# Softmax stage of a two-layer hybrid: mask and row minimum in one VectorE operation, the transposes split in two, and ScalarE's reads in another order

## The chip, the cores and the metric

The kernel runs on one core of one Trainium2 chip. A core has five engines that run side by side and meet only at semaphores: TensorE (PE in the profile; PEld is its loading of weights), VectorE (DVE), ScalarE (ACT), GpSimd (POOL) and SyncE (SP), which issues transfers. TensorE reads SBUF and writes PSUM; VectorE and ScalarE read and write both; GpSimd works on SBUF alone. The metric is the device time of one execution in microseconds (us). Three runs of the kernel before took 4517.3, 4521.35 and 4523.68 us; the median is 4521.35 us.

## The reference, cut to what matters

The program is eight residual stages over an array of 32 sequences x 256 positions x 128 features. The change touches the third of them alone, causal softmax attention with 16 heads of 64:

```python
# per sequence, x: 256 x 128
h = layernorm(x) * ln_w + ln_b
q = einsum(h, W_q) + b_q; k = einsum(h, W_k) + b_k; v = einsum(h, W_v) + b_v    # 16 heads of 64
scores = q @ k.T / sqrt(64)          # 256 x 256 for each head
scores = where(causal, scores, very_negative)
z = softmax(scores) @ v
x = x + z @ W_o + b_o
```

A row of scores needs its maximum over the columns that the causal mask leaves, exp(score - maximum), the sum of these, and the division. All of it is in fp32.

## The kernel before, in words

The stages follow one another, each in a block of its own. In the softmax stage (`softmax_attention`, L566) an item is one sequence; there are 32. The heads are taken two at a time: `PAIRS` is 8, g counts the pairs of an item and k counts pairs over all items. Because of the causal mask only three of the four 128 x 128 blocks of a head's scores are computed: columns 0 to 127 for the first tile of rows and 256 more for the second, together `SCORES` = 384 columns a head.

Each engine has one program in program order, written out by hand with semaphores: a loop over steps s, and in it a loop over the eight pairs. `pipelined` (L38) shifts the items against each other: while step s projects item s, it does the attention of item s-1 and the tail of item s-2. What one round g of that loop does on each engine sets the order of everything:

- PE (`step`, L828): `scores` of pair k, one use of the shared PSUM bank `ps_j`, `turn` of pair k-2, `values` of pair k-3, a second use of `ps_j`.
- `scores` (L788) writes one of two PSUM tiles `ps_s`. It first writes the mask there: two bf16 matmuls of an identity with `neg_mask_bf` (L796, 384 columns each), and then accumulates the four products of q and k on it (L800).
- DVE (`step`, L658): the reciprocal of pair k-1's sums (L669); in round 5 the residual add of item s-2 (L674), which empties `ps_j` of the output projection; the row maxima of pair k in two reductions with a minus sign (L682, L683); a read of v from `ps_j` (L649) if the round has one; and the copy of pair k-2's transposed probabilities from PSUM to SBUF (L690).
- ACT (`step`, L716): a read of `ps_j` (`read_j`, L701: x, or the q and the k of a pair, L713 and L714); the exponentials of pair k, four of them with their sums, from `ps_s` (L728); the copy of pair k-3's values (L737); the second read of `ps_j`.
- POOL (L632): four multiplications of pair k-1's exponentials with their reciprocals.
- `turn` (L803): six transposes of the probabilities of pair k-2 into the PSUM tile `ps_t` (L809). `values` (L812): probabilities times v of pair k-3 into `ps_z`.

The bank `ps_j` has one buffer and 15 uses an item, in the order of `J_USES` (L572): two a round. A use can only be written when the engine that reads the use before it has done so (`piece_ready` for q, k and v; `xt_ready` for x; `added` for the output projection, uses o0 and o1). So PE, ACT and DVE pass this bank to and fro:

```python
J_USES = ["x", "q0", "q1", "q2", "q3", "q4", "v0", "q5", "o0", "o1", "v1", "q6", "v2", "q7", "v3", None]
```

Round 0 thus has x and q0, round 1 q1 and q2, round 2 q3 and q4, round 3 v0 and q5, round 4 o0 and o1, round 5 v1 and q6, round 6 v2 and q7, round 7 v3 alone. The queues are in order: an engine that waits for one thing does nothing that stands behind it.

## Time and profile before

| what | value |
|---|---|
| median of three runs | 4521.35 us (4517.3 to 4523.68) |
| profiled execution, its own time | 4526.19 us |
| its span, first to last instruction | 4524.4 us, 156185 instructions |
| busy over the span | PE 3785.9 (84%), PEld 2730.2 (60%), DVE 3153.9 (70%), ACT 2281.5 (50%), POOL 1642.5 (36%) |
| softmax stage in the span | about 284 to 1539 us |
| 400 to 1400 us, all in that stage | PE 200.00 of each 200 us, granted clock 1.00, DVE 109 to 112, ACT 117 to 120, POOL 132 to 134 |

The profile is one execution of the program taken by the hardware's profiler. Rows of a timeline give the start in the span, the duration, the engine, the line of the kernel, the operation, output and inputs, the shape, and how many like instructions were merged into the row; in brackets how long the engine stood idle before, and what released it. Ends of matmuls are modelled, so a PE that is busy all the time need not be at its limit; the distance from one start to the next says more. Times of a timeline row have two decimals, so differences are good to 0.01 us.

### The profile page before, as it was taken

To read this page: it belongs to the slowest core of one execution; us is meant where nothing else is said; L and a number is where in the kernel's file an instruction comes from. 1 tells how busy PE (TensorE), PEld (TensorE's weight loads), DVE (VectorE), ACT (ScalarE), POOL (GpSimd) and SP (SyncE) were. 2 spreads that over 40 slices of the span, in tenths; PEclk is the share of its full clock that TensorE was granted. 3 is DMA by queue.
4 is the path that set the end of the run, shared out by engine and by line. 5 is a ranking of instruction groups with operands and counts; after the bars stand their busy time and mean duration, and the time that the engine had idled before them with its cause. 6 is when DMAs were issued, how large, how long until landed. Compare 5 with 4: busy or idle time off the path is not lost. (4 is left out here: it accounts for less than half of the span.)

```text
span 4524.4 us, 156185 instructions
## 1 busy us (share of the span) xinstructions
PE 3785.9 (84%) x55663; PEld 2730.2 (60%) x55663; DVE 3153.9 (70%) x10297; ACT 2281.5 (50%) x6822; POOL 1642.5 (36%) x2412
## 2 busy tenths in 40 slices
PE   5669999999999848988888888888888885677776
PEld 4646666666666535666666666666666664454454
DVE  5845555555555657998888888888888885555556
ACT  1336555555555435665565656555656551233331
POOL 1326666666666520222222222222222223333333
PEclk9979999999999989998898989899999996789896
DMA  4000000000000031122111211121122121000001
GB/s 97 0 0 1 1 0 0 0 0 0 0 0 1 9 66 28 32 41 44 41 37 35 44 41 39 32 44 41 30 42 44 41 44 51 2 0 0 0 0 38
DMA packets 344750, 109.36 MB, mean 24 GB/s; under 512 B 288184, under 2 KB 332752, under 8 KB 344144
## 3 DMA queue, kind: packets, MB, share of 16 engines
q1 hardware_dynamic: 336160, 97.34, 10.2%
q8 instruction: 389, 6.37, 0.6%
q10 hardware_dynamic: 7984, 3.87, 0.4%
q14 instruction: 217, 1.78, 0.1%
HBM read 53.96 MB, written 47.19 MB: 22 GB/s over the span
## 5 line engine op out<-in xcount | busy, mean ns | idle before, releaser
L632 POOL TENSOR_SCALAR soft_probs<-soft_probs,soft_inv 128x128 f32<-128x128 f32 (+1 forms) x1024 | 763.1, 763 | 416.6 <-DVE soft_inv L669 416.6
L1275 ACT COPY delta_featT<-delta_ps_f 128x512 f32<-128x512 f32 x1024 | 575.1, 616 | 577.2 <-PE delta_ps_f L1390 575.0
L1390 PE MATMUL delta_ps_f<-const_ident,delta_feat_k 128*128 128x128 f32 x2048 | 440.1, 298 | 241.7 <-issue 204.0
L728 ACT ACTIVATE soft_probs<-soft_ps_s,soft_neg_max 128x128 f32<-128x128 f32 (+1 forms) x1024 | 416.3, 421 | 304.8 <-DVE soft_neg_max L683 304.3
L1114 DVE SCALAR_TENSOR_TENSOR delta_feat_q<-delta_y_q 128x256 f32<-128x256 f32 x1024 | 472.9, 462 | 22.9 <-ACT delta_y_k L1301 22.8
L1121 DVE TENSOR_TENSOR delta_feat_k<-delta_y_k 128x256 f32<-128x256 f32 x1024 | 439.5, 429 | 0.0
L1213 DVE TENSOR_TENSOR delta_products<-delta_solved,delta_coeff 128x31 f32<-128x31 f32 (+15 forms) x992 | 355.8, 359 | 108.7 <-ACT delta_y_k L1301 55.4
L1390 PE MATMUL delta_ps_f<-const_ident,delta_feat_q 128*128 128x128 f32 x2048 | 411.8, 285 | 17.2 <-issue 17.2
L1390 PEld LDWEIGHTS delta_ps_f<-const_ident,delta_feat_k 128*128 128x128 f32 x2048 | 233.7, 145 | 315.1 <-issue 247.2
L1375 PE MATMUL delta_ps_j<-w_delta_qkvb,delta_hT 128*128 128x512 f32 x768 | 399.3, 630 | 0.5 <-ACT delta_hT L1292 0.5
L1211 DVE TENSOR_TENSOR delta_solved<-delta_solved,delta_products 128x31 f32<-128x31 f32 (+15 forms) x992 | 393.6, 397 | 3.5 <-PE delta_ps_f L1390 0.2
L1404 PE MATMUL delta_ps_g<-delta_featT 128*32 128x65 f32 x16384 | 357.2, 225 | 29.4 <-issue 23.1
L1404 PEld LDWEIGHTS delta_ps_g<-delta_featT 128*32 128x32 f32 x16384 | 264.0, 111 | 191.6 <-issue 146.9
L690 DVE COPY soft_probsT<-soft_ps_t 128x768 f32<-128x768 f32 x256 | 244.6, 956 | 95.2 <-PE soft_ps_t L809 95.2
L682 DVE TENSOR_REDUCE soft_neg_max<-soft_ps_s 128x2 f32<-128x256 f32 x256 | 108.5, 424 | 284.1 <-PE soft_ps_s L800 284.1
L1574 DVE TENSOR_TENSOR rot_sm<-rot_ps_s,const_causal 128x512 f32<-128x512 f32 x256 | 169.0, 681 | 168.4 <-PE rot_ps_s L1700 168.4
L1390 PEld LDWEIGHTS delta_ps_f<-const_ident,delta_feat_q 128*128 128x128 f32 x2048 | 269.2, 147 | 21.9 <-issue 21.8
L1044 POOL COPY delta_qk_kept<-delta_qk 128x512 f32<-128x512 f32 x64 | 43.1, 673 | 602.6 <-PE delta_ps_e L1439 578.2
L800 PE MATMUL soft_ps_s<-soft_kT,soft_qT 64*128 64x128 f32 (+1 forms) x2048 | 238.0, 351 | 0.0
L809 PEld LDWEIGHTS soft_ps_t<-const_ident,soft_probs 128*128 128x128 f32 x1536 | 181.4, 141 | 78.5 <-issue 59.3
L825 PE MATMUL soft_ps_z<-soft_probsT,soft_v 128*64 128x256 f32 (+1 forms) x2048 | 222.9, 339 | 0.6 <-ACT soft_zT L737 0.6
L1013 POOL TENSOR_TENSOR delta_o<-delta_o,delta_den 128x1024 f32<-128x1024 f32 x64 | 127.8, 1996 | 259.1 <-DVE delta_den L1142 259.1
(266 smaller groups left out, 8529.7 us busy)
## 6 DMA issues: line engine op xcount, KB each, us to landing
scratch_gram<-delta_gram SPq DMA_DIRECT2D x256, 68.0 KB, 4.3
delta_lanes<-scratch_gram SPq DMA_DIRECT2D x32, 544.0 KB, 4.3
scratch_solved<-delta_solved SPq DMA_DIRECT2D x32, 512.0 KB, 5.1
delta_inverse<-scratch_solved SPq DMA_DIRECT2D x256, 64.0 KB, 2.2
scratch_before<-residual SPq DMA_DIRECT2D x32, 128.0 KB, 1.8
residual<-scratch_before SPq DMA_DIRECT2D x8, 512.0 KB, 10.5
scratch_after<-residual SPq DMA_DIRECT2D x256, 16.0 KB, 1.4
residual<-scratch_after SPq DMA_DIRECT2D x32, 128.0 KB, 2.1
```

The source lines that it names most:

```text
L632: pool.tensor_scalar(probs[w][:, i, cols], probs[w][:, i, cols], inv[w][:, i, j:j + 1], None, ALU.mult).then_inc(probs_ready, 1)
L690: dve.tensor_copy(probsT[g % 2][:, :, :], halves(ps_t)[:, :, 0:SCORES]).then_inc(pt_ready, 1)
L728: mm = act.activation(probs[w][:, i, cols], halves(ps_s[g % 2])[:, i, cols], ACT.Exp, bias=neg_max[w][:, i, j:j + 1], accum_out=sums[w][:, ...
L800: mm = pe.matmul(dst[:, i, cols], q[rows, g, tile * P:(tile + 1) * P], key[rows, g, 0:(tile + 1) * P], start=False, stop=(tile == 1))
L1114: dve.scalar_tensor_tensor(out=feat["q"][:, unit % RING, :, :], in0=t[:, unit % HS, 2:2 + F].unsqueeze(1).broadcast_to([P, 2, F]), scalar=1.0,
L1121: dve.tensor_tensor(feat["k"][:, unit % RING, :, :], t[:, unit % HS, 2:2 + F].unsqueeze(1).broadcast_to([P, 2, F]), windows(t, unit % HS), ...
L1211: dve.tensor_tensor(out[:, 0:r, r:L], out[:, 0:r, r:L], part, ALU.add).then_inc(lane_done, 1)
L1213: dve.tensor_tensor(part, out[:, 0:r, j:r].broadcast_to([P, r, later]), coeff[:, j, r:L].unsqueeze(1).broadcast_to([P, r, later]), ALU.mul ...
L1275: act.copy(featT[i][:, :, :].rearrange("p n (c s) -> p c n s", c=2)[:, :, :, 0:L], ps_f[i][:, :].rearrange("p (c n s) -> p c n s", c=2, s= ...
L1375: mm = pe.matmul(dst[:, :], hT[:, g2 * P:(g2 + 1) * P], w_qkvb[:, HS * half:HS * (half + 1), at:at + E], start=True, stop=True)
L1390: mm = pe.transpose(ps_f[i][:, at:at + P], feat[n][:, unit % RING, half, :], const["ident"][:, :])
L1404: mm = pe.matmul(ps_g[n % 2][L * q:L * (q + 1), at:at + 2 * L + 1], keys[:, 0:L], keys[:, 0:2 * L + 1], start=(half == 0), stop=(half == 1))
```

## The change

It is all in the softmax stage. The sign of q is turned (its scale and bias become negative), so that the scores come out negative. The two mask matmuls in `scores` go. In place of the two maximum reductions there are four `tensor_tensor_reduce` operations a pair, one for each head and tile of rows: each reads scores from PSUM and the mask, now +1e30, from SBUF, writes their sum to `probs` in SBUF, and gives the minimum over the row. ScalarE's exponentials read these sums from SBUF, in place, with scale -1 and the minimum as bias; `ps_s` is then free when the four minima are done, no longer when the exponentials are. The six transposes of a pair are split: three stand where `turn` stood, and three behind the second use of `ps_j`, at the end of the round. The copy of transposed probabilities moves from the later part of DVE's round g (for pair k-2) to the beginning of the next one (for pair k-3). On ScalarE the second `read_j` now stands ahead of the copy of the values. In the setup, five small VectorE operations go, and the mask table is three times as wide (192 KB in place of 64 KB).

```diff
@@ vector: step
                 for g in range(PAIRS):
                     k = PAIRS * (s - 1) + g
+                    if alive(live, g, 3):
+                        dve.wait_ge(pt_turned, count(k - 3))
+                        if begun(k - 5):
+                            dve.wait_ge(pv_done, count(k - 5))
+                        dve.tensor_copy(probsT[(g - 3) % 2][:, :, :], halves(ps_t)[:, :, 0:SCORES]).then_inc(pt_ready, 1)
...
                         if begun(k - DEPTH):
-                            dve.wait_ge(exp_ready, count(k - DEPTH))
+                            dve.wait_ge(pt_turned, count(k - DEPTH))
+                        dve.nop(nofuse=True)
                         src = halves(ps_s[g % 2])
-                        dve.tensor_reduce(neg_max[w][:, :, 0], src[:, :, 0:P], AX, ALU.max, negate=True).then_inc(max_ready, 1)
-                        dve.tensor_reduce(neg_max[w][:, :, 1], src[:, :, P:SCORES], AX, ALU.max, negate=True).then_inc(max_ready, 1)
+                        for i in range(2):
+                            for j, cols in ((0, slice(0, P)), (1, slice(P, SCORES))):
+                                dve.tensor_tensor_reduce(probs[w][:, i, cols], src[:, i, cols], const["neg_mask"][:, cols], 1.0, NOTHING, ALU.add, ALU.min,
+                                                         neg_max[w][:, i, j:j + 1]).then_inc(max_ready, 1)
                     if live(0):
                         read_v(s, u, J_USES[2 * g])
-                    if alive(live, g, 2):
-                        dve.wait_ge(pt_turned, count(k - 2))
...
-                        dve.tensor_copy(probsT[g % 2][:, :, :], halves(ps_t)[:, :, 0:SCORES]).then_inc(pt_ready, 1)
@@ scalar: step
-                        act.wait_ge(max_ready, count(k, 2))
-                        if begun(k - DEPTH):
-                            act.wait_ge(pt_turned, count(k - DEPTH))
+                        act.wait_ge(max_ready, count(k, 4))
+                        act.nop(nofuse=True)
...
-                                mm = act.activation(probs[w][:, i, cols], halves(ps_s[g % 2])[:, i, cols], ACT.Exp, bias=neg_max[w][:, i, j:j + 1],
+                                mm = act.activation(probs[w][:, i, cols], probs[w][:, i, cols], ACT.Exp, scale=-1.0, bias=neg_max[w][:, i, j:j + 1],
...
+                    if live(0):
+                        read_j(s, u, J_USES[2 * g + 1])
                     if alive(live, g, 3):
...
                         act.copy(zT[w][:, at, :], ps_z[:, 0:S]).then_inc(z_ready, 1)
-                    if live(0):
-                        read_j(s, u, J_USES[2 * g + 1])
@@ tensor: scores, turn, step
-                    pe.wait_ge(exp_ready, count(k - 2))
+                    pe.wait_ge(max_ready, count(k - 2, 4))
...
-                for i in range(2):
-                    pe.matmul(dst[:, i, 0:SCORES], const["ident_bf"][:, :], const["neg_mask_bf"][:, :], start=True, stop=False)
...
-            def turn(k, g):
+            def turn(k, g, i):
                 pe.wait_ge(probs_ready, count(k, 4))
-                if begun(k - 1):
+                if i == 0 and begun(k - 1):
                     pe.wait_ge(pt_ready, count(k - 1))
...
                     if alive(live, g, 2):
-                        turn(k - 2, g)
+                        turn(k - 2, g, 0)
                     if alive(live, g, 3):
                         item, w = (s - 1, 1 - u) if g >= 3 else (s - 2, u)
                         values(item, k - 3, (g - 3) % PAIRS, w)
                     use_j(s, u, 2 * g + 1, live)
+                    if alive(live, g, 2):
+                        turn(k - 2, g, 1)
```

## Rows read from the trace of the kernel before

**Rows 1.** Busy time of one item; columns: window, length, PE, PEld, DVE, ACT, POOL, clock, DMA.

```profile
800.70:838.98 38.28, 38.28 (x268) 25.57 (x266) 21.12 (x43) 22.70 (x89) 25.45 (x36) 1.00 0.00 0
```

**Rows 2.** Timeline of PE, one round: start, duration, engine, line, operation, shape, count.

```profile
801.97 1.13 PE L785 MATMUL soft_ps_j<-w_soft_v,soft_xT 128*128 128x512 f32 x2
802.93 0.82 PE L809 MATMUL soft_ps_t<-const_ident,soft_probs 128*128 128x128 f32 x6
803.68 0.87 PE L825 MATMUL soft_ps_z<-soft_probsT,soft_v 128*64 128x256 f32 x8
804.48 0.70 PE L781 MATMUL soft_ps_j<-soft_xT,w_soft_q 128*128 128x256 f32 x2
805.45 0.49 PE L796 MATMUL soft_ps_s<-const_neg_mask_bf,const_ident_bf 128*128 128x384 bf16 x2
805.61 0.33 PE L796 MATMUL soft_ps_s<-const_neg_mask_bf,const_ident_bf 128*128 128x384 bf16 x1
805.87 0.93 PE L800 MATMUL soft_ps_s<-soft_kT,soft_qT 64*128 64x128 f32 x8
806.72 1.13 PE L785 MATMUL soft_ps_j<-w_soft_v,soft_xT 128*128 128x512 f32 x2
```

**Rows 3.** Timeline of PE: first use of `ps_j` in the rounds that follow.

```profile
811.48 1.12 PE L785 MATMUL soft_ps_j<-w_soft_v,soft_xT 128*128 128x512 f32 x2
...
815.28 0.33 PE L751 MATMUL soft_ps_j<-const_ident,soft_xn 128*128 128x128 f32 x1
...
819.38 0.70 PE L781 MATMUL soft_ps_j<-soft_xT,w_soft_q 128*128 128x256 f32 x2
...
824.14 0.70 PE L781 MATMUL soft_ps_j<-soft_xT,w_soft_q 128*128 128x256 f32 x2
...
828.90 1.12 PE L785 MATMUL soft_ps_j<-w_soft_v,soft_xT 128*128 128x512 f32 x2
...
833.65 2.05 PE L765 MATMUL soft_ps_j<-w_soft_o,soft_zT 128*128 128x128 f32 x16
...
840.25 1.13 PE L785 MATMUL soft_ps_j<-w_soft_v,soft_xT 128*128 128x512 f32 x2
```

**Rows 4.** Timeline of ACT in round 1 (first exponential, copy, reads of q).

```profile
820.63 0.47 ACT L713 ACTIVATE soft_qT<-soft_ps_j,w_soft_bq 128x256 f32<-128x256 f32 x1 [1.30 <-PE soft_ps_j L781]
...
821.36 0.37 ACT L728 ACTIVATE soft_probs<-soft_ps_s,soft_neg_max 128x128 f32<-128x128 f32 x1
...
822.94 0.40 ACT L737 COPY soft_zT<-soft_ps_z 128x256 f32<-128x256 f32 x1
823.19 0.52 ACT L713 ACTIVATE soft_qT<-soft_ps_j,w_soft_bq 128x256 f32<-128x256 f32 x1
```

**Rows 5.** Timeline of DVE: residual add, maxima, read of v, copy, and what follows.

```profile
801.04 0.42 DVE L674 TENSOR_TENSOR residual<-residual,soft_ps_j 128x256 f32 x1 [1.12 <-PE soft_ps_j L765]
802.09 0.42 DVE L682 TENSOR_REDUCE soft_neg_max<-soft_ps_s 128x2 f32<-128x256 f32 x1 [0.63 <-PE soft_ps_s L800]
802.43 0.68 DVE L683 TENSOR_REDUCE soft_neg_max<-soft_ps_s 128x2 f32<-128x512 f32 x1
803.13 0.69 DVE L649 TENSOR_TENSOR soft_v<-soft_ps_j,w_soft_bv 128x512 f32<-128x512 f32 x1
...
808.54 0.96 DVE L690 COPY soft_probsT<-soft_ps_t 128x768 f32<-128x768 f32 x1
809.42 0.59 DVE L91 TENSOR_SCALAR soft_xn<-residual,soft_mv,soft_rstd 128x128 f32 x2
```

**Rows 6.** Timeline of DVE in a later stage: an operation with two inputs and an accumulator.

```profile
2497.47 0.41 DVE L1114 SCALAR_TENSOR_TENSOR delta_feat_q<-delta_y_q 128x256 f32<-128x256 f32 x1
2497.81 0.07 DVE L1114 DVE_READ_ACCUMULATOR delta_feat_q<-delta_y_q 128x1 f32 x1
2497.81 0.41 DVE L1121 TENSOR_TENSOR delta_feat_k<-delta_y_k 128x256 f32<-128x256 f32 x1
```

**Rows 7.** ACT by line: the same width read from SBUF and from PSUM; count, busy us, mean ns, idle.

```profile
L430 ACT ACTIVATE mix_ka<-mix_kr 128x256 f32<-128x256 f32 x64 | 26.7, 417 | 4.1
...
L444 ACT ACTIVATE mix_kr<-mix_ps_k 128x256 f32<-128x256 f32 x64 | 24.2, 378 | 0.9 <-PE mix_ps_k L466 0.9
```

More of the change, by code:

```diff
@@ L34 @@
 QKVB = 3 * E + 1
-MASKED = -1e30
+MASKED, NOTHING = 1e30, 3e38
 def pipelined(eng, n, lag, step, ahead=0):
@@ L206, in _ @@
             dve.tensor_copy(bv_wide[:, :], bv_col[:, 0:1].broadcast_to([P, P])).then_inc(prepared, 1)
-            dve.tensor_scalar(weight["soft_bq"][:, :], weight["soft_bq"][:, :], E ** -0.5, None, ALU.mult)
-            for c in (0, 2):
-                dve.tensor_copy(const["neg_mask_bf"][:, c * P:(c + 1) * P], const["neg_mask"][:, :])
-            dve.memset(const["neg_mask_bf"][:, P:2 * P], 0.0)
-            dve.tensor_copy(const["ident_bf"][:, :], const["ident"][:, :])
+            dve.tensor_scalar(weight["soft_bq"][:, :], weight["soft_bq"][:, :], -E ** -0.5, None, ALU.mult)
             for n, (srcs, dst) in enumerate(rounds):
@@ L712, in read_j @@
                         act.wait_ge(s_done, count(s - 2, PAIRS, g + 1))
-                    act.activation(qT[u][:, g, :], ps_j[:, 0:S], ACT.Identity, bias=weight["soft_bq"][:, g:g + 1], scale=E ** -0.5)
+                    act.activation(qT[u][:, g, :], ps_j[:, 0:S], ACT.Identity, bias=weight["soft_bq"][:, g:g + 1], scale=-E ** -0.5)
                     act.activation(kT[u][:, g, :], ps_j[:, S:2 * S], ACT.Identity, bias=weight["soft_bk"][:, g:g + 1]).then_inc(piece_ready, 1)
@@ L799, in scores @@
                         rows = slice(E * i, E * (i + 1))
-                        mm = pe.matmul(dst[:, i, cols], q[rows, g, tile * P:(tile + 1) * P], key[rows, g, 0:(tile + 1) * P], start=False, stop=(tile == 1))
+                        mm = pe.matmul(dst[:, i, cols], q[rows, g, tile * P:(tile + 1) * P], key[rows, g, 0:(tile + 1) * P], start=True, stop=True)
                 mm.then_inc(s_done, 1)
-            def turn(k, g):
+            def turn(k, g, i):
                 pe.wait_ge(probs_ready, count(k, 4))
-                if begun(k - 1):
+                if i == 0 and begun(k - 1):
                     pe.wait_ge(pt_ready, count(k - 1))
-                for i in range(2):
-                    for c in range(3):
-                        mm = pe.transpose(halves(ps_t)[:, i, c * P:(c + 1) * P], probs[(g - 2) % DEPTH][:, i, c * P:(c + 1) * P], const["ident"][:, :])
-                mm.then_inc(pt_turned, 1)
+                for c in range(3):
+                    mm = pe.transpose(halves(ps_t)[:, i, c * P:(c + 1) * P], probs[(g - 2) % DEPTH][:, i, c * P:(c + 1) * P], const["ident"][:, :])
+                if i == 1:
+                    mm.then_inc(pt_turned, 1)
             def values(item, k, at, w):
@@ L1804, in constants @@
     i, t = np.arange(P), np.arange(S)
+    above = np.where(i[None, :] <= i[:, None], 0.0, MASKED)
     gap = t[None, :] - 1 - i[:, None]
@@ L1813, in constants @@
         "decay": np.concatenate([decay, decay[:, 0:P]], axis=1).astype(np.float32),
-        "neg_mask": np.where(i[None, :] <= i[:, None], 0.0, MASKED).astype(np.float32),
+        "neg_mask": np.concatenate([above, np.zeros((P, P)), above], axis=1).astype(np.float32),
         "strict32": np.tile((np.arange(B)[None, :] < np.arange(B)[:, None]).astype(np.float32).reshape(1, -1), (P, 1)),
@@ L1844, in program @@
             const.update({k: keep(ctx0, "const_" + k, list(cst[k].shape)) for k in LAYER0_TABLES})
-            const["ident_bf"] = keep(ctx0, "const_ident_bf", [P, P], BF16)
-            const["neg_mask_bf"] = keep(ctx0, "const_neg_mask_bf", [P, P + S], BF16)
             weight.update({k: keep(ctx0, "w_" + k, v) for k, v in layer0.items()})
```

2 lines of the change are left out of this document (removed).

## The prediction

> **What bounds the kernel now.** I read the page's busy shares, the windows over the softmax stage, then the timelines of PE, ACT and DVE over one item. In that stage PE is busy for all of an item's 38.28 us at a granted clock of 1.00 (its 2.4 GHz level), ACT for 22.70, DVE for 21.12 and POOL for 25.45 [rows 1]. The reader is to see two bounds that lie on each other. The first is PE's stream. A round such as the one with v1 and q6 goes v .96, six transposes .75, values .80, q and k .97, masks .42, scores .85, together 4.75 us, which is the distance to the next round's v [rows 2]; nothing in it waits. The second is the way of the bank ps_j in rounds with two q: PE starts q1 at 819.38, ACT reads it from 820.63 (1.25), the exponentials begin .73 later and take 1.58, the copy of the values .25, and from the second read to PE's next use it is .95 [rows 3, 4]. That sum is 4.76 as well, the distance from q1 to q3. So in two rounds of eight ACT's order is as tight as PE's columns.
>
> The eight distances between first uses of ps_j in an item are, in order, x to q1 4.10, q1 to q3 4.76, q3 to v0 4.76, v0 to o0 4.75, o0 to v1 6.60, v1 to v2 4.75, v2 to v3 4.76, v3 to x 3.80 [rows 2, 3], 38.28 in all. The sum below is made on them.
>
> **What goes from PE.** The second mask follows the first by .16, so the two stream for .32; the other .10 of their .42 comes before the first scores, which have another tile shape (64 rows) [rows 2]. I keep that .10, as the group ahead of the scores has 128 rows afterwards too. Per round PE saves .32; at most .42. Splitting the transposes costs PE nothing in this count: of the .75, .10 is again the change of shape ahead of the values, and the six take .65; three of them now stand ahead of the values (.32 and the .10), three behind the second use (.32 and the .10 ahead of the scores that I have kept). The second use of ps_j therefore comes .96 + .42 + .80 = 2.18 after the first, not 2.51. Were the new wait ahead of the last three late, PE's next scores would stand behind it; but POOL, whose multiplications it waits for, is busy 25.45/8 = 3.2 us of a round [rows 1] and the first three waited for the same four, so I cost it at nothing.
>
> **What DVE does in a round now.** Count from the start of a round's scores. The copy is first in the queue and waits for the last transposes. A copy today starts at 808.54, .11 after the values that follow the transposes (803.68 and a round of 4.75 make 808.43) and the next operation comes .88 after it [rows 2, 5]. So: copy at .11, reciprocal at .99, minima from about 1.2 (the scores let DVE start at .97: 802.09 less the scores' 801.12, which is .85 ahead of v).
>
> No row shows the new operation. The nearest are the reductions it replaces: .42 for 256 elements and .68 for 512 make .26 per 256, and the next starts .34 after a 256 one, so .08 to .09 an instruction is fixed [rows 5]. An operation with two inputs and an accumulator hands over .34 after its start as well, its accumulator read beside the next one [rows 6]. Four operations over 768 elements: .77 + 4 x .085 = 1.11 us, against .77 + .17 for the two of before. The low bound is .94, if a doubled count is free. The upper one: each runs to its end (.42 and, .13 less, .29; 1.42 for the four), with .08 for the accumulator behind each, 1.75. I take 1.11, as both rows hand over early. VectorE: DVE Perf Modes of the Trainium skill says in its "Rules for kernel authors" not to fuse for speed but to keep the number of operations low, which speaks against this part. Rows 5 agree that a number has a price, two more fixed parts or .17 of the 1.11.
>
> The read of v follows at 2.33 and frees the bank .75 later (.69 and .06 to reach PE), at 3.07. PE wants it at .85 + 2.18 = 3.03: .04 lost in the round of v2. In the v0 round the first use itself is .24 late (below) and covers it; with v3 nobody waits.
>
> **The residual add** loses. It stands behind copy and reciprocal, so it starts at 1.15, takes .42 [rows 5], and v1 can start at 1.60 after the scores, not .85. Today it ran while PE did the scores (801.04 to 801.46, ahead of v1 at 801.97). o0 to v1: 6.60 - .32 + .75 = 7.03.
>
> **ACT.** The last minimum ends at 1.2 + 1.11 + .08 = 2.39, so exponentials start at 2.45. They read SBUF now: 417 against 378 ns for the same width [rows 7], four times .04, so 1.74 for 1.58. Bounds: 0 to .16. The second read follows at once, its copy of the values (.25) moved behind it; the copy is wanted a round later, so that costs nothing. x to q1: 2.45 + 1.74 + .95 = 5.14 after the scores, less .85, is 4.29, although PE could do it in 3.78. From q to q: 1.25 + .73 + 1.74 + .95 = 4.67.
>
> **Sum for one item.** x to q1 +.19; q1 to q3 and q3 to v0 -.09 each; v0 to o0 -.32; o0 to v1 +.43; v1 to v2 -.32; v2 to v3 -.28; v3 to x -.32. Together -.80, times 32 items -26 us. Five VectorE operations of the setup go and 128 KB more is loaded; I put both at nothing, within 1 us. The profiled execution took 4526.2, so it becomes 4500; the median of the runs is 5 us lower, and against that I forecast 4495 us. With the exponentials free of the .16, x to q1 and the two q rounds give .48 more an item, 4480. With small errors in the handovers the forecast's own range is 4468 to 4511.
>
> **Rivals.**
> *Everything hides.* PE keeps streaming and the full 8 x .32 = 2.58 an item comes out: 4438 us. For it: PE never stops today. Against it: the q rounds are at their limit on ACT too, and the residual add has no cover. It needs both to be wrong.
>
> *The minima are dear (the slower side).* Place: four operations ahead of the exponentials and of the read of v. Each .08 more an operation hits x to q1 at full, the round of v2 at full, and from .15 on delays round 0's reciprocal, then the v0 round beyond .20. At 1.42 for the four (.31 more) an item loses .31 + .16 + .11 + .31 = .89, and the gain is gone: 4524. At 1.75 (.64 more): .64 + .49 + .44 + .29 (the v1 round) + .64 = 2.50, net 1.70 slower, times 32 is 54: 4576. It decides from 1.39 us for the four on. Against it: both rows that hand over early; for it: no row has this operation. VectorE: DVE Perf Modes of the Trainium skill, in "The DRAIN you can't avoid", has the next VectorE operation wait until the pipe is empty. By that rule, a handover at the full duration, the four would take the 1.42 and nothing would be won. The trace does not agree for the reductions, which hand over .08 earlier [rows 5]; for the new operation no run shows it yet.
>
> *The masks were not what PE waited for.* If ps_j paced every round, the masks' .32 would fall into waits: only +.19 + .43 - .18 would be left, .44 an item, 4535. Against it: in the v rounds the read of v ends at 803.82 and PE uses the bank at 804.48, .66 later [rows 2, 5].
>
> **How the numbers follow.** The forecast's case .50, everything hides .14, dear minima .26, masks not waited for .10. A difference of .2%, 9 us, is what can be told from no change. Faster than that: .48 of the forecast's case and all of the second, .62. Within it: .02, .11 of the third (around 1.4 us) and .02 of the last, .15. Slower: .15 and .08, .23. The range reaches to 4450 towards full cover and to 4545 towards dear minima and leaves about .07 out on either side; as it holds cases of both signs, the likeliest one's own range is the one above.
>
> **What would show it.** In the trace of the changed kernel: scores to v and v to second use at .85 and 2.18; DVE's copy .11 after the scores' start and the four minima 1.1 us from first start to the read of v; ACT's exponentials from SBUF at about .04 more each; x to q1 at 4.3 and q to q at 4.7, longer than PE's 4.43; v1 waiting for the residual add .75 us once an item; the v rounds at 4.43. Wrong it would be above all if the four took 1.4 or more, if v1 came .85 after the scores, or if an item did not take 37.5 us.

## The result, and the profile after

Four runs of the changed kernel took 4460.68 to 4465.6 us, median 4463.64; four of the kernel before, beside them, 4522.52. The ratio is 0.9871, with an interval of 0.9854 to 0.9889: 58.9 us faster, where 26 were forecast. The direction and the range (4450 to 4545) held, the size did not: about half of the gain comes from a stage that the prediction left out.

From the page of the kernel after, the span, the first part (busy time) and the queue of the third that brings PE's instructions (packets, MB, share):

```profile
span 4463.2 us, 156519 instructions
PE 3715.8 (83%) x55151; PEld 2698.6 (60%) x55151; DVE 3171.1 (71%) x11829; ACT 2310.8 (52%) x6822; POOL 1638.1 (37%) x2412
q8 instruction: 388, 6.36, 0.6%
```

The span is 61.2 us shorter than the 4524.4 of before. PE has 512 fewer matmuls, the masks, and DVE is busy for a little longer. Where the time went is answered by cutting the span into stages. The windows from the first to the last start of PE in two of them, softmax and then the delta stage (`delta_attention`, the second layer's first attention, which the change does not touch); columns as in [rows 1]. Of before:

```profile
280.70:1542.50 1261.80, 1243.48 (x8512) 824.30 (x8512) 675.16 (x1370) 728.37 (x2849) 813.47 (x1118) 0.98 0.00 0
1690.60:3795.50 2104.90, 1779.89 (x39360) 1350.77 (x39360) 1764.24 (x6583) 1224.14 (x3072) 458.11 (x567) 0.91 0.19 38
```

and of after:

```profile
281.50:1512.10 1230.60, 1176.65 (x8000) 789.77 (x8000) 692.99 (x2906) 757.30 (x2849) 813.61 (x1118) 0.98 0.00 0
1659.90:3733.10 2073.20, 1773.84 (x39360) 1353.02 (x39360) 1763.33 (x6583) 1224.08 (x3072) 456.95 (x567) 0.92 0.19 39
```

The softmax stage is 31.2 us shorter, near the 26 of the sum. The delta stage, with the same 39360 matmuls and the same 6583 VectorE operations, is 31.7 us shorter. All the other stages are within 1.3 us.

**Inside the softmax stage** the steps can be read one by one. One item, the answer to [rows 1]:

```profile
802.17:839.46 37.29, 36.14 (x253) 24.48 (x251) 21.71 (x92) 23.60 (x90) 25.44 (x35) 1.00 0.00 0
```

37.29 us for 38.28; PE is now idle for 1.15 us of it, DVE and ACT do a little more. PE's timeline of the round with v1 and the start of the next, the answer to [rows 2]:

```profile
823.20 2.05 PE L763 MATMUL soft_ps_j<-w_soft_o,soft_zT 128*128 128x128 f32 x16
825.08 0.49 PE L804 MATMUL soft_ps_t<-const_ident,soft_probs 128*128 128x128 f32 x3
825.50 0.93 PE L796 MATMUL soft_ps_s<-soft_kT,soft_qT 64*128 64x128 f32 x8
827.11 1.10 PE L783 MATMUL soft_ps_j<-w_soft_v,soft_xT 128*128 128x512 f32 x2 [0.68 <-DVE residual L675]
828.04 0.49 PE L804 MATMUL soft_ps_t<-const_ident,soft_probs 128*128 128x128 f32 x3
828.46 0.87 PE L821 MATMUL soft_ps_z<-soft_probsT,soft_v 128*64 128x256 f32 x8
829.26 0.70 PE L779 MATMUL soft_ps_j<-soft_xT,w_soft_q 128*128 128x256 f32 x2
...
830.23 0.49 PE L804 MATMUL soft_ps_t<-const_ident,soft_probs 128*128 128x128 f32 x3
830.65 0.93 PE L796 MATMUL soft_ps_s<-soft_kT,soft_qT 64*128 64x128 f32 x8
831.51 1.13 PE L783 MATMUL soft_ps_j<-w_soft_v,soft_xT 128*128 128x512 f32 x2
```

Two things are to be seen: the round from v1 to v2 takes 4.40 us (4.75 in [rows 2]), and ahead of v1 stands the 0.68 us in which PE waits for the residual add. DVE's timeline, the new operation in a round with a read of v, the answer to [rows 5]:

```profile
835.19 0.96 DVE L664 COPY soft_probsT<-soft_ps_t 128x768 f32<-128x768 f32 x1 [1.03 <-PE soft_ps_t L804]
836.06 0.17 DVE L670 RECIPROCAL soft_inv<-soft_sums 128x4 f32<-128x4 f32 x1
836.19 0.29 DVE L686 CUSTOM_DVE_ANT_0 soft_probs<-soft_ps_s,const_neg_mask 128x128 f32<-128x128 f32 x1
836.41 0.08 DVE L686 DVE_READ_ACCUMULATOR2_ANT soft_neg_max<- 128x1 f32 x1
836.41 0.42 DVE L686 CUSTOM_DVE_ANT_0 soft_probs<-soft_ps_s,const_neg_mask 128x256 f32<-128x256 f32 x1
...
837.31 0.69 DVE L645 TENSOR_TENSOR soft_v<-soft_ps_j,w_soft_bv 128x512 f32<-128x512 f32 x1
```

A minimum over 128 columns hands over after .22, one over 256 after .34, and their accumulators are read beside the next operation: 836.19 to 837.31, 1.12 us for the four. And ACT in a round with two q, the answer to [rows 4]:

```profile
808.42 0.40 ACT L726 ACTIVATE soft_probs<-soft_probs,soft_neg_max 128x128 f32<-128x128 f32 x1
...
810.17 0.46 ACT L712 ACTIVATE soft_qT<-soft_ps_j,w_soft_bq 128x256 f32<-128x256 f32 x1
810.53 0.47 ACT L713 ACTIVATE soft_kT<-soft_ps_j,w_soft_bk 128x256 f32<-128x256 f32 x1
810.89 0.37 ACT L737 COPY soft_zT<-soft_ps_z 128x256 f32<-128x256 f32 x1
```

The exponentials take 1.75 us from SBUF, the second read follows at once, and the copy of the values stands behind it.

**In the delta stage** nothing that is computed has changed, so the question is what ends PE's idle time there. Most of the stage is a loop of 13 passes over two items each; behind twelve of them the loop's branch is taken. PE's timeline at the start of one pass, of before:

```profile
2735.66 0.66 PE L1404 MATMUL delta_ps_g<-delta_featT 128*32 128x65 f32 x32
2741.40 0.68 PE L1390 MATMUL delta_ps_f<-const_ident,delta_feat_k 128*128 128x128 f32 x2 [5.08 <-DVE delta_feat_q L1114]
2741.88 0.63 PE L1390 MATMUL delta_ps_f<-const_ident,delta_feat_q 128*128 128x128 f32 x2
2742.30 0.64 PE L1390 MATMUL delta_ps_f<-const_ident,delta_feat_k 128*128 128x128 f32 x2
2744.04 0.69 PE L1390 MATMUL delta_ps_f<-const_ident,delta_feat_q 128*128 128x128 f32 x2 [1.10 <-issue]
```

and of after:

```profile
2690.64 0.66 PE L1402 MATMUL delta_ps_g<-delta_featT 128*32 128x65 f32 x32
2695.72 0.69 PE L1388 MATMUL delta_ps_f<-const_ident,delta_feat_k 128*128 128x128 f32 x2 [4.42 <-issue]
2696.20 0.63 PE L1388 MATMUL delta_ps_f<-const_ident,delta_feat_q 128*128 128x128 f32 x2
...
2697.05 0.64 PE L1388 MATMUL delta_ps_f<-const_ident,delta_feat_q 128*128 128x128 f32 x2
```

Both stand still for 4 to 5 us behind the loop's branch. Before then stops a second time, for 1.1 to 2.0 us, behind each of the twelve branches, and what ended it is "issue": no semaphore, nothing that the profile shows as work. The place is always the same. Counted in records (of matmuls, weight loads, waits and address arithmetic of PE), the first 26 behind the branch are matmuls and weight loads from ahead of it that PE still had in its queue; then come 18 of the loop's own, and then the stop, ahead of the 45th. After has no such stop, as the waits of the two kernels by line show (busy us, mean ns, idle before and what ended it):

```profile
L1390 PE MATMUL delta_ps_f<-const_ident,delta_feat_q 128*128 128x128 f32 x2048 | 411.8, 285 | 17.2 <-issue 17.2
L1388 PE MATMUL delta_ps_f<-const_ident,delta_feat_q 128*128 128x128 f32 x2048 | 411.3, 283 | 1.3 <-issue 1.2
```

From branch to branch a pass takes 129.9 us before and 127.3 after; 2.64 us times 12 is the whole 31.7. The second stop itself is some 17 of them. The clock goes with it: behind every branch of both kernels it falls to the lower of PE's two levels (1.2 GHz) 2 to 6 us after the branch, while PE stands or has just begun again, and a pass has 23.9 us at that level before and 19.3 after (granted clock over the loop 0.91 and 0.92). How the other 15 us divide between the clock and smaller waits, no run separates.

The trace also has the transfers that bring instructions. PE's come on queue q8 in pieces of 16.4 KB (6.36 MB by 388); the queue is PE's, as waits added to PE alone change its count of pieces (table below). In before, behind the branch, it starts a piece at 1.2 us and the next at 5.4 us (means over eleven passes). The second stall begins where the first piece ends, by this reading, and it ends 1.2 to 1.6 us behind the end of the next piece's transfer, in each of the 48 stalls of before and of the three runs below that have one (e2, e9, e10). The Trainium skill, Runtime: NRT & Kernel Launch, "Instruction fetch mechanics", has instructions come in blocks of 16 KiB, 256 of them, and a taken branch out of what is held wait for a fetch; PE's pieces of 16384 bytes and a stop of 4 to 5 us behind each branch agree.

Without the masks PE's program ahead of this loop is shorter: two matmuls with their weight loads in each of the 64 rounds that are written out are 256 instructions. With waits and address arithmetic I took it to be 278, one piece and 22, so that the loop's start lies 22 instructions further from the end of its piece. The traces have it at 272: ahead of the delta stage PE, with its weight loads and waits, has 22078 records before and 20846 after, 1232 fewer, and 960 of these are the 80 that go from each of twelve repeats of the softmax loop's pass. That is one piece and 16, six off what the experiments assume. The theory to test: the delta stage's gain is this place, not anything that the change computes.

### The profile page after: what moved, and what is told of

It reads as the page before. It is cut to its first block and busy times, and to the rows that moved or that the text cites. A ratio compares the mean times of both kernels' runs of the same rounds, so it can differ in the third digit from the quotient of the medians.

```text
span 4463.2 us, 156519 instructions
## 1 busy us (share of the span) xinstructions
PE 3715.8 (83%) x55151; PEld 2698.6 (60%) x55151; DVE 3171.1 (71%) x11829; ACT 2310.8 (52%) x6822; POOL 1638.1 (37%) x2412
## 3 DMA queue, kind: packets, MB, share of 16 engines
q8 instruction: 388, 6.36, 0.6%
## 5 line engine op out<-in xcount | busy, mean ns | idle before, releaser
L726 ACT ACTIVATE soft_probs<-soft_probs,soft_neg_max 128x128 f32<-128x128 f32 (+1 forms) x1024 | 452.3, 444 | 341.8 <-DVE soft_neg_max L686 341.8
L686 DVE CUSTOM_DVE_ANT_0 soft_probs<-soft_ps_s,const_neg_mask 128x128 f32<-128x128 f32 (+1 forms) x1024 | 305.5, 354 | 3.7 <-PE soft_ps_s L796 3.2
L804 PE MATMUL soft_ps_t<-const_ident,soft_probs 128*128 128x128 f32 x1536 | 255.0, 275 | 7.1 <-POOL soft_probs L628 6.1
L804 PEld LDWEIGHTS soft_ps_t<-const_ident,soft_probs 128*128 128x128 f32 x1536 | 191.7, 141 | 113.8 <-issue 66.4
```

The lines of the kernel that those rows point to most:

```text
L686: dve.tensor_tensor_reduce(probs[w][:, i, cols], src[:, i, cols], const["neg_mask"][:, cols], 1.0, NOTHING, ALU.add, ALU.min, neg_max[w][: ...
L726: mm = act.activation(probs[w][:, i, cols], probs[w][:, i, cols], ACT.Exp, scale=-1.0, bias=neg_max[w][:, i, j:j + 1], accum_out=sums[w][: ...
L804: mm = pe.transpose(halves(ps_t)[:, i, c * P:(c + 1) * P], probs[(g - 2) % DEPTH][:, i, c * P:(c + 1) * P], const["ident"][:, :])
```

## The experiments

The first four ran on one chip, the next four on another and the last four on a third, each time with the kernel before beside them; its median there was 4509.6, 4502.2 and 4506.7 us, so stages of different groups can differ for the chip alone, the delta stage by some 20 us (after and e3 have the same number of instructions on PE, and 2073.1 and 2052.8). Ratios are to that; the first two rows of the table are those of the result above. What the stages took:

| run | ratio to before, interval | softmax stage | item | delta stage | 2nd stall | q8 pieces |
|---|---|---|---|---|---|---|
| before | 1 | 1261.7 | 38.29 | 2104.8 | 1.1 to 2.0 | 389 |
| after | .9871 [.9854, .9889] | 1230.4 | 37.20 | 2073.1 | none | 388 |
| e1 before, 234 words more | .9938 [.9922, .9955] | 1258.8 | 38.29 | 2057.7 | none | 390 |
| e2 after, 22 words more | .9929 [.9913, .9946] | 1228.6 | 37.18 | 2095.1 | 1.5 to 2.1 | 388 |
| e3 residual add first | .9818 [.9801, .9834] | 1206.8 | 36.46 | 2052.8 | none | 388 |
| e4 masks and minimum only | .9895 [.9879, .9912] | 1238.5 | 37.57 | 2055.6 | none | 388 |
| e5 ACT's old order | .9929 [.9909, .9949] | 1254.4 | 38.01 | 2058.0 | none | 388 |
| e6 whole turns | .9854 [.9833, .9875] | 1217.3 | 36.88 | 2056.5 | none | 388 |
| e7 e3, 57 words more | .9800 [.9779, .9822] | 1208.3 | 36.47 | 2035.5 | none | 376 |
| e8 e3, 67 words more | .9798 [.9772, .9823] | 1205.7 | 36.47 | 2046.2 | none | 376 |
| e9 new orders only | 1.0027 [1.0017, 1.0037] | 1274.2 | 38.68 | 2087.3 | 0.95 to 1.65 | 389 |
| e10 e3, 30 words more | .9912 [.9894, .9929] | 1208.8 | 36.47 | 2099.0 | 2.6 to 2.9 | 388 |
| e11 e3, 45 words more | .9862 [.9838, .9887] | 1207.0 | 36.47 | 2073.3 | none | 376 |
| e12 e7, other order of uses | .9842 [.9824, .9859] | 1223.2 | 37.04 | 2050.2 | none | 376 |

Stages, items and stalls are of the profiled execution, in us; an item is the mean over more than twenty of them. "Words" are instructions put into PE's program.

### The place of the delta loop (e1, e2)

```diff
+        @block.gpsimd
+        def _(pool):
+            pool.memset(early_cell[:, :], 0.0).then_inc(early, 1)
...
         @block.tensor
         def _(pe):
+            for _ in range(468):
+                pe.wait_ge(early, 1)
             pe.wait_ge(loaded, 16 * len(loads))
```

```profile
281.10:1540.00 1258.90, 1240.55 (x8512) 823.60 (x8512) 675.32 (x1370) 728.25 (x2849) 813.45 (x1118) 0.99 0.00 0
1687.40:3745.30 2057.90, 1771.90 (x39360) 1351.13 (x39360) 1765.07 (x6583) 1224.40 (x3072) 462.40 (x567) 0.92 0.19 39
```

```profile
281.00:1509.70 1228.70, 1173.66 (x8000) 789.10 (x8000) 692.80 (x2906) 756.68 (x2849) 813.59 (x1118) 0.98 0.00 0
1657.90:3753.20 2095.30, 1783.18 (x39360) 1356.30 (x39360) 1763.71 (x6583) 1224.38 (x3072) 457.94 (x567) 0.91 0.19 39
```

The kernel before, with nothing but idle waits added, loses its second stall and is 0.62% faster, 28 us. The kernel after, with 22 words added, gets a second stall (1.5 to 2.1 us, behind 12 of the loop's own records in every pass) and its delta stage is 37 us longer than e1's on the same chip. PE at the start of a pass of e2:

```profile
2831.73 0.68 PE L1395 MATMUL delta_ps_f<-const_ident,delta_feat_k 128*128 128x128 f32 x2 [4.58 <-issue]
...
2834.79 0.69 PE L1395 MATMUL delta_ps_f<-const_ident,delta_feat_k 128*128 128x128 f32 x2 [1.95 <-DVE delta_feat_k L1126]
```

The reader should not be misled by the releaser's name: DVE's operation was the last semaphore, but the stall ended, here as in the other passes, 1.3 to 1.5 us behind the end of a piece's transfer. The theory is borne out in both directions, and the rivals (the mask table, addresses, the clock after another softmax stage) fall: e1 has none of the change and has the gain, and the one small tile that e1 and e2 add is in both, while their effects are opposite. The clock goes with the stall: 23.6 us of a pass are at the lower level in e2 and 19.6 in e1.

### The residual add ahead of the copy (e3)

```diff
+                    if g == 5 and live(2):
+                        x = tiles(residual, s - 2)
+                        dve.wait_ge(o_done, count(s - 2))
+                        dve.wait_ge(bias_added, count(s - 2))
+                        dve.tensor_tensor(x, x, ps_j[:, 0:S].rearrange("p (j d) -> p j d", j=TB), ALU.add).then_inc(added, 1)
                     if alive(live, g, 3):
                         dve.wait_ge(pt_turned, count(k - 3))
...
                         dve.reciprocal(inv[w][:, :, :], sums[w][:, :, :]).then_inc(inv_ready, 1)
-                    if g == 5 and live(2):
...
```

> The kernel after, with the residual add of round 5 put ahead of the copy of the transposed probabilities on DVE; as many instructions as after. Theory (v1 in ps_j waits 0.68 us for this add because the copy and the reciprocal stand ahead of it): the wait goes, the distance o0 to v1 falls from 7.02 to about 6.35 us, an item from 37.29 to about 36.6, the softmax stage from 1230 to about 1208 us, the delta stage stays at 2073, and the whole comes to about 4442 us. Rival (PE's order gives it back, since the turn and the minima of that round then come later): o0 to v1 falls, and the next distance, v1 to v2, grows from 4.40 by as much; softmax stage 1225 to 1235 us, whole 4460 to 4468 us.

PE's o1 and v1, in this kernel:

```profile
811.92 2.05 PE L763 MATMUL soft_ps_j<-w_soft_o,soft_zT 128*128 128x128 f32 x16
...
815.08 1.13 PE L783 MATMUL soft_ps_j<-w_soft_v,soft_xT 128*128 128x512 f32 x2
```

and DVE's add and copy there:

```profile
814.14 0.42 DVE L664 TENSOR_TENSOR residual<-residual,soft_ps_j 128x256 f32 x1 [3.13 <-PE soft_ps_j L763]
814.48 0.95 DVE L669 COPY soft_probsT<-soft_ps_t 128x768 f32<-128x768 f32 x1
```

DVE had stood idle for 3.13 us ahead of the add, so the add costs the copy at most its own .34. o1 to v1 is 3.16 for 3.91, no other distance grows by more than .03, and the item falls by .74, to 36.46. The forecast's .75 for this wait was right, and it was a wait that the change made for itself.

### The parts of the change (e4, e5, e6, e9)

e4 undoes the split, the place of the copy and ACT's order, and keeps masks, minimum and exponentials from SBUF; e5 undoes ACT's order alone, e6 the split and the copy's place alone. e9 is the kernel before with the orders alone. For e5, for instance:

```diff
                         mm.then_inc(exp_ready, 1)
-                    if live(0):
-                        read_j(s, u, J_USES[2 * g + 1])
                     if alive(live, g, 3):
...
                         act.copy(zT[w][:, at, :], ps_z[:, 0:S]).then_inc(z_ready, 1)
+                    if live(0):
+                        read_j(s, u, J_USES[2 * g + 1])
```

and for e6:

```diff
                     if alive(live, g, 2):
                         turn(k - 2, g, 0)
+                        turn(k - 2, g, 1)
...
                     use_j(s, u, 2 * g + 1, live)
-                    if alive(live, g, 2):
-                        turn(k - 2, g, 1)
```

with the copy of the probabilities behind the first `read_v`, for pair k-2, as before.

> The kernel after, with the other edits undone: mask and minimum in one operation and exponentials from SBUF are kept, but the turns are whole again and at their old place, the copy of the transposed probabilities stands behind the read of v again, and ScalarE copies the values ahead of its second read of ps_j again. Prediction's view (the minima and the masks make the gain, the rest costs v1's wait): an item takes 37.0 to 37.6 us against 37.29, the softmax stage 1220 to 1240 us. Rival (the saving of the masks is lost without the new orders, since four minima of 1.12 us stand ahead of the read of v and of the copy, and the exponentials come later): an item takes 38.3 us or more and the stage 1262 us or more, so that the kernel stands at 4490 us or above, with the delta stage at 2073.

> The kernel after, with ScalarE's order alone undone: it copies pair k-3's values ahead of its second read of ps_j again. Prediction's view (the second read of a round then ends the length of that copy later, and ps_j is handed over later in the rounds whose second use is a q, which is three of eight, and o0 to o1 is DVE's): an item takes 0.4 to 1.2 us more than 37.20, the softmax stage 1243 to 1270 us. Rival (the copy hides, since PE writes the second use only after the values, and the read waits for that longer than for the copy): the item stays within 0.1 us and the stage within 3 us of 1230. The delta stage keeps the short form of the loop's start in both (2053 to 2073 us).

> The kernel after, with the turns whole again and the copy of the transposed probabilities behind the read of v again, for pair k-2; the masks, the exponentials from SBUF and ScalarE's new order stay. Prediction's view (split turns cost PE nothing and bring v1's wait, for the copy stands ahead of the residual add): v1's wait falls by the copy, about 0.45 us an item, and the reads of v lie as in after, so an item takes 36.6 to 37.2 us and the stage 1212 to 1231 us. Rival (with the copy late, the values of the next round wait for it, or the whole turn stands between the first and second use of ps_j and lengthens each round): an item takes 37.5 us or more and the stage 1240 us or more.

> The kernel before, with the two new orders alone: turns split in two with the copy ahead of the reciprocal for pair k-3, and ScalarE's second read of ps_j ahead of its copy of the values. Masks on PE, two maximum reductions and exponentials from PSUM as before. Theory (the parts nearly add: with the masks off, the three rounds with two q's save .25 to .33 us each by ScalarE's order, and split turns cost .32 us an item net): an item takes 38.29 - .8 + .3 = 37.8 us, the softmax stage about 1246 us. Rival (with the masks on PE the second read is early enough anyway, so the orders pay only with the masks off): an item takes 38.2 us or more and the stage 1260 us or more.

The distances between the starts of ps_j's uses, in us, from PE's timelines, are the view that tells these apart; the two columns of a pair are from a round's first use to its second, and from there to the next round's first.

| | before | e9 | e4 | e5 | e6 | after | e3 |
|---|---|---|---|---|---|---|---|
| q0 to q1 | 2.29 | 2.57 | 2.73 | 2.82 | 2.46 | 2.58 | 2.57 |
| round with two q | 2.52 + 2.24 | 2.19 + 2.57 | 2.52 + 2.32 | 2.19 + 2.65 | 2.52 + 2.10 | 2.19 + 2.38 | 2.19 + 2.37 |
| round of v2 | 2.51 + 2.24 | 2.18 + 2.57 | 2.51 + 2.06 | 2.18 + 2.24 | 2.51 + 2.06 | 2.18 + 2.24 | 2.18 + 2.24 |
| o1 to v1 | 3.16 | 3.91 | 2.84 | 3.91 | 2.84 | 3.91 | 3.16 |
| item | 38.29 | 38.68 | 37.57 | 38.01 | 36.88 | 37.20 | 36.46 |

Masks and minimum alone (e4) bring .72 us an item. ACT's order brings .69 more with whole turns (e4 to e6) and .81 with split ones (e5 to after), nearly all of it in the three places where a second q is read. The split and the early copy cost .32 (e6 to after) because they bring v1's wait of .75 with them; without that wait they bring .42 (e6 to e3). With the masks still on PE (e9) ACT's order brings nothing: a round with two q stays at 4.76, as PE's own stream is that long [rows 2], and only v1's wait is left, so the kernel is slower than before. My theory for e9, that the parts add, fell, and the rival held. e4, e5 and e6 came out in the ranges of the prediction's view, but not for all its reasons: in e6 v1's wait is gone altogether and not by .45, and the rounds with v, which I had as in after, take 4.57 for 4.42.

That difference is the other thing that these runs show. PE's timeline of e6:

```profile
802.29 0.70 PE L779 MATMUL soft_ps_j<-soft_xT,w_soft_q 128*128 128x256 f32 x2
802.83 0.59 PE L779 MATMUL soft_ps_j<-soft_xT,w_soft_k 128*128 128x256 f32 x2
803.36 0.93 PE L796 MATMUL soft_ps_s<-soft_kT,soft_qT 64*128 64x128 f32 x8
804.43 0.70 PE L779 MATMUL soft_ps_j<-soft_xT,w_soft_q 128*128 128x256 f32 x2 [0.15 <-ACT soft_kT L713]
```

With whole turns only the scores lie between the second use and the next first use, and a second q takes longer than that to be read; with split turns three transposes (.42) fill the gap.

### How far the place goes (e7, e8, e10, e11)

The same waits as in e1, in the kernel of e3: 57, 67, 30 and 45 words.

> The residual add first, and 114 more waits on PE in the setup (57 instruction words), which put the start of PE's delta loop about 10 words ahead of the end of a fetched piece. Theory (what PE has in hand at the loop's start must last until the next piece lands): PE runs dry after some 10 instructions instead of about 39 to 45, the stall is longer than the 1.1 to 1.75 us seen there, and the delta stage takes 2095 us or more on a chip where 67 words in hand take 2053. Rival (only one narrow place is bad, or the earlier gain was chance): the delta stage stays at about 2053 to 2073 us. The softmax stage is 1207 us in both.

> The residual add first, and 134 more waits on PE in the setup (67 instruction words), which put the start of PE's delta loop at the start of a fetched piece, so that 256 instructions are in hand behind the branch. Theory: no second stall, the delta stage as with 67 words in hand or up to 5 us less (2048 to 2073 us), the whole at about 4420 to 4440 us. Rival (a piece border right at the branch makes the first fetch dearer, or the last piece of a pass runs over into another one): the second stall is away but the first one is longer than 4.7 us, and the delta stage takes 2080 us or more.

> The residual add first, and 60 more waits on PE in the setup (30 instruction words): about 30 to 37 words of PE's delta loop are left in the piece at the branch. Theory (second piece lands some 4 us behind the first): PE stalls again behind about 30 instructions, for 1.5 us or more, and the delta stage takes 2090 to 2100 us where 67 words left take 2053 to 2058. Rival (the narrow place was only about 38 to 45): no second stall, 2035 to 2058 us.

> The residual add first, and 90 more waits on PE in the setup (45 instruction words): about 15 to 22 words of PE's delta loop are left in the piece at the branch. Theory (second piece lands some 4 us behind the first): PE stalls behind about 15 to 22 instructions, for 2 us or more, and the delta stage takes 2095 us or more. Rival (as with 57 words, where no second stall came and the stage took 2035.5): 2035 to 2058 us; then it is not the words in hand at the branch that decide, but when the fetches ahead of the branch fall, which go on past the loop's end and stand in the way of the first piece behind it.

At 30 words the theory held: the second stall comes earlier, behind 4 of the loop's own records, and is longer, 2.6 to 2.9 us, and the delta stage takes 2099 us. PE waits there longer than in any other run; the costliest waits of e10 in that stage (total, times, longest):

```profile
PE delta_ps_f L1395 <- issue: 182.0, 118, 7.5
PE delta_ps_f L1395 <- DVE delta_feat_k L1126: 77.9, 12, 7.7
```

At 45 and at 57 what I expected fell: I had 45 words in hand before and 67 after, and so some 20 and 10 left and longer stalls; there was none. The count was wrong, not the theory. Of the records ahead of the stall only 18 are the loop's. With the 16 between, after has 34 in hand, so that 22 words more leave 12 and 30 leave 4: these are the numbers of records ahead of the stall in e2 and e10. At 45, 57 and 67 words the loop's start has then gone over into the next piece and has more than 200 instructions in hand; there is no second stall, and PE's queue fetches 376 pieces in place of 388, one a pass less in e11 (22 for 23). e8's 2046 us are a little under its range. What was seen is thus a stall with 4, 12 and 18 in hand and none with 34 (after) or more; what lies between 18 and 34 was not tried.

e7 shows a second price of the same kind. PE's queue fetches on past the loop's end. In before the last of these useless pieces starts 0.2 to 0.7 us behind the branch and the wanted one 1.2 us behind it, and that takes 1.85 us (eleven passes); in e7 the useless one starts 0 to 1.2 us ahead of the branch, and the wanted one takes 1.21 us. Which is which can be told from the thirteenth branch, which is not taken: there the piece at about 1 us is missing in both, and the other is not. Within e7 the wanted piece takes 1.39 to 1.54 us where the useless one starts less than .3 us ahead of the branch, and 0.97 to 1.44 where it starts .6 or more ahead. The first stop is 3.3 to 4.1 us in e7, 4.2 to 5.1 in before. The pass is 124.8 us for e7 and 126.0 for e3, on different chips. e11 has no second stall either, yet its delta stage is 38 us longer than e7's, on another chip and with the useless fetch .1 us behind the branch; what else differs in it stays open.

### Another order of the bank's uses (e12)

```diff
-    J_USES = ["x", "q0", "q1", "q2", "q3", "q4", "v0", "q5", "o0", "o1", "v1", "q6", "v2", "q7", "v3", None]
+    J_USES = ["x", "q0", "q1", "q2", "q3", "v0", "q4", "v1", "o0", "o1", "q5", "v2", "q6", "v3", "q7", None]
```

> The residual add first, 57 instruction words more on PE, and another order of the uses of ps_j: x, q0, q1, q2, q3, v0, q4, v1, o0, o1, q5, v2, q6, v3, q7, so that one round fewer has two reads of q on ScalarE. Theory (a round with two q's costs 4.57 us, one with a q and a v 4.42): an item falls from 36.46 to about 36.3 us, the softmax stage from 1208 to about 1203 us. Rival (v as a second use is read on DVE behind the four minima, later than where it stands first, and delays the next round's scores): an item rises to 36.6 us or more. The delta stage is the 2035 us that 57 words gave in both.

It was slower, 37.04 us an item. The rounds with a v as second use take 4.43, as those with a v first, so the loss is not in them. It comes a round later, where the item ends. DVE reads v3 as round 6's second use at 793.34 and then does the next item's normalising (793.95), so that round 7's copy starts .89 us behind the scores (794.45 and 793.56), in after .11. The minima are .74 late by that, ACT idles .25 us for them ahead of its exponentials (796.67), and in the next round the four minima start .85 us behind x where after has .35; x to q1 takes 4.77 where after has 4.28. So the rival held, with one step other than it was put: what the late read of v delays is the next round's copy and minima, not its scores. This is read off the timelines, not tested. Its delta stage can't be set beside e7's, as the new order changes the length of PE's program too.

The fastest of all are e7 and e8, the residual add first and the loop moved: 0.980 of before, with intervals that end below the one of after.

## Why the prediction was wrong, and where it was right

**The step that failed is the frame of the sum.** It added what one softmax item gains, times 32, and put everything else at nothing: the setup, and without a word the stages that the diff doesn't touch. The setup was right (the softmax stage starts at 281.6 for 280.8). The delta stage was not: -31.7 us, by e1 28 us of the total from place alone. The profile of before had what was needed to name this as an unknown with a bound. In the delta stage the costliest wait of PE is for no engine, as the waits of before show (total, times, longest; they hold both stops):

```profile
PE delta_ps_f L1390 <- issue: 221.2, 123, 5.1
PE delta_ps_f L1390 <- DVE delta_feat_q L1114: 34.0, 8, 5.1
```

A change that takes 272 instructions out of PE's program moves each loop behind it against the fetched pieces. The stall at stake was to be seen, 1.1 to 2.0 us behind twelve branches, 17 us in all, and it could have gone either way: e10, 30 words further than e3, has one of 2.6 to 2.9. The 31.7 us are more than this stall alone, with the clock that goes with it.

**The softmax terms**, each against its distance in after:

- PE's rounds with v: 4.40 to 4.43, forecast 4.43; v to second use 2.15 to 2.18, forecast 2.18. That splitting the transposes costs PE nothing was right and too little: beside e6 it gives .15 in a round with a v, as the cover for the second read.
- The four minima: 1.12, taken as 1.11 between .94 and 1.75. The rival with dear minima, which decided from 1.39, is out, and so is the reading of "The DRAIN you can't avoid" in VectorE: DVE Perf Modes of the Trainium skill by which they would take 1.42: each operation starts .07 to .08 ahead of the end of the one before it.
- They start 1.11 after the scores, forecast 1.2 (copy at .11, its successor .87 later). For that the .04 that the round of v2 was to lose did not come: v2 to v3 4.43 for 4.48.
- Exponentials 1.75, forecast 1.74. From the second read to PE's next use .88, forecast .95, since the two reads hand over after .36 each now (810.17, 810.53, 810.89) where [rows 4] had .52 for one. So a round with two q takes 4.57 on average, forecast 4.67.
- x to q1 4.28, forecast 4.29. o0 to v1 7.02, forecast 7.03, and e3 confirms its cause. v3 to x 3.52, forecast 3.48.

Together an item takes 37.20 on average, forecast 37.48; the .28 are two times .10 from the rounds with two q and the rest from v1 to v3. 1.09 times 32 would be 35; the stage gained 31. The 26 items of the loop's passes make 28 of these, so the first and last items, which are not in the steady rhythm, gained less.

**Of the other rivals**, "everything hides" gave 4438 and "the masks were not what PE waited for" 4535. The first needed an item of 35.7 us, the second one of 38.7; neither is near. That the time fell between forecast and first rival has nothing to do with either, and that the range held owes nothing to its reasons: its lower part stood for full cover in the softmax stage. That stage's 31 us alone make about 4490, close to the forecast; the other half came from the stage that was left out, and with it the likeliest case's own range, 4468 to 4511, was missed by 4 us.

## What to carry to other kernels

Before a sum is trusted, cut both spans into stages and see that the untouched ones kept their length; after an edit that changes the number of instructions, a loop further on can gain or lose tens of microseconds by where its start falls in the fetched pieces, and a few dozen idle waits on that engine tell this from the edit in one run. When several edits come together, ask of each order whether it brings a wait of its own: here the early copy brought v1's, and moving one add ahead of it was worth as much as the mask. An order that frees a resource earlier is worth nothing while the stream of the engine that wants it is just as long (e9).

## What the runs showed of the hardware that I had not expected

- Behind the branch of the delta loop PE stands for 4.2 to 5.1 us each pass (before), and it stops a second time, for 0.95 to 2.9 us, when the piece with the branch's target holds 4 to 18 more of the loop's instructions (before, e2, e9, e10); with 34 (after) it does not. The softmax loop has no such stop: PE is busy throughout in before, and in after its items alternate by .2 us at most.
- In the delta loop the granted clock goes with the second stop: 23.6 to 23.9 us of a pass are at the lower level (1.2 GHz) in before, e2 and e9 and 21.3 in e10, 17.1 to 20.2 in the kernels without it.
- PE's fetch goes on past the loop's end. Where such a useless piece starts behind the branch (before) the wanted one takes 1.85 us, where it starts ahead of it (e7) 1.21.
- 234 instruction words that do nothing made the kernel before 0.62% faster.
- The VectorE operation that adds, takes a minimum and writes both out hands over after .22 us for 128 and .34 us for 256 columns, with one input in PSUM; its accumulator's reading (.08) lies beside the next operation.
